# Another merge order for the two token streams of a four-layer gated decoder kernel

## The chip, the cores and the metric

One core of one Trainium2 chip. The metric is the device time of one execution in microseconds (us). TensorE does the matrix products and transposes, VectorE and ScalarE the elementwise work, GpSimd (POOL in the profile) a few elementwise steps and weight loads, SyncE (SP) the other transfers.

## What is computed

32 sequences of 64 tokens of 128 features pass through four layers, each a gated attention over a context and a gated feed-forward part, every part on the layer norm of x:

```python
x = x + tanh(g_xattn[0]) * L0_xattn(layernorm(x), ctx, mask, bias)   # a0: 16 heads, clamped q, k, v, softmax
x = x + tanh(g_ffn[0])   * L0_ffn(layernorm(x))                      # f0: 8 experts pick 16 tokens each
x = x + tanh(g_xattn[1]) * L1_xattn(layernorm(x), ctx)               # a1: 16 heads of 64, causal
x = x + tanh(g_ffn[1])   * L1_ffn(layernorm(x))                      # f1: int8 quantised product
x = x + tanh(g_xattn[2]) * L2_xattn(layernorm(x), ctx, mask)         # a2: squared relu in place of exp
x = x + tanh(g_ffn[2])   * L2_ffn(layernorm(x))                      # f2: 31 experts (top 3) and a shared one
x = x + tanh(g_xattn[3]) * L3_xattn(layernorm(x), ctx)               # a3: 16 heads, softmax
x = x + tanh(g_ffn[3])   * L3_ffn(layernorm(x))                      # f3: gate, up, down, all quantised to 4 bits in blocks of 16
```

## The kernel before

The 2048 tokens are four groups of 512, that is four tiles of 128. Two streams, stream 0 and stream 1 (`SLOTS`), take two groups each, one after the other: a stream does two turns, and in each the stages a0, f0, a1, f1, a2, f2, a3, f3 (`STAGES`) on its 512 tokens. Stream 1 has a stage `prep` ahead, which quantises weights. Each stream has SBUF buffers and four of the eight PSUM banks of its own. The streams share nothing but weights, constants and the engines.

For each engine each stage is written as a generator: the code between two `yield`s, a wait with the instructions behind it, is called a piece here. `weave` makes an engine's instruction list from the two streams' pieces by a table of digits, `ORDER`: digit 0 takes the next piece of stream 0, digit 1 the next one of stream 1. Within a stream the order is fixed; the table says only how the two are merged. As an engine works its list off in order, a piece that waits holds up everything behind it, the other stream's pieces too. TensorE has 1448 pieces (722 of stream 0), VectorE 1197 (565), ScalarE 886 (441), GpSimd 267 (121). SyncE's list isn't merged by a table.

What the stages do, as far as the change and the prediction need it:

- *Norm* (`norm`): VectorE takes moments (L855, L859), GpSimd the inverse root in six steps (L472 to L487), VectorE writes xn (L864), TensorE transposes it (L1442).
- *a0, a3* (`soft_tiles`, `soft_scores`, `turn_probs`, `values`): projections k (L1450), v (L1454), q (L1460); for each of the four tiles scores (L1515), row maxima and their subtraction on VectorE (L1368 and L1376 in a3), Exp on ScalarE (L614), transposes (L1469), a copy out (L588), values (L1477) and the division (L906); then a transpose (L1485), the out projection (L1493, L1501) and the addition into x (L871). a2 is the same with squares for Exp and scores at L1741.
- *f1*: ends on TensorE with L1727.
- *f2*: a router (L1766, a chain of small VectorE steps), then for each of 32 experts, up (L1773) with Gelu (L749), a broadcast of the gates (L1779), their product on VectorE (L1341), down (L1784); at the end the bias (L1809), a transpose (L1814) and L871.
- *f3*: VectorE quantises in chains of 16 dependent steps and a scaling (`quantise`, L927 to L977), once for xn (128x512) and twice for a pair of hidden tiles (128x1024); between them transposes, gate and up products (L1834 to L1843), Silu (L792), the product of the two (L1398), transposes of the result (L1863), down (L1849) and L871.

An addition L871 ends each stage but a1 and f1. Matmuls on float32 data show as two instructions each. ScalarE loads a table when it changes between Exp, Gelu and Silu.

Of the kernel before, what the change touches and what calls it, by code (L numbers as in the profile page):

```python
# [70 lines left out]
        "1111000000011111111111111111111110000111111000000111100000011111100011111100000001100000001000100000011111111111"  # L71
        "1110000001111111100000011111100000000111111000000001111101000001100111111101011101010100000000010100010000001111"
        "1111111111110000001111111000000111111111111",
    "act":
        "1100000010000000001000000000011011100111111001111001001111100011110000000010000000000000010000010000000000000001"
        "1100100100000100010000100001000000000111100011111110011000001111111111111111110111111100011110000001111101111000"
        "0111011111111000000000111110111111101111111000001001101001010000000000000000000000000011111111101001111010111110"
        "0000000100000010000001110010011011111111101010110111111010111111111101111100110111111111101100111111111100000100"
        "0000000000000110110101100000010100100000000101001000000000001000011110111110000100011110000100111100100000000000"
        "0001000010000000110000100011100000011101111111111111000011111111010111110000011011000111110111111000001111100001"  # L80
        "1110111111111110111110111100001110011110111000000100000000001100000011010011110100011111011110011111010100000000"
        "111110000001110000100110010011111111011111111111111111111110011011110111111111111111101100100111111111",
    "dve":
        "1100101111100001010101010101010101111110001010101000101010111111111101010001010101010100010101011111111010111111"
        "1101010011111001001011101110000001110101010111010101000011111111111111110011000011110111110100000101010101111111"
        "1111110000100100001111100011100001010110100101000000001111110001000111101000001000001111000001010101010101000001"
        "1110101010000000000000000000000000000011100000000111000001110000011100111001000100000001111111011011111110001001"
        "0101010000001000010001001011011001000100000001010001000111111111111110011011010000000010101000011111111011001101"
        "1101110100111011000001010000000000001011111000000101010101111000101010111110101000011111111100100101110111101100"
        "0000001010101010111010101111111100111000011011111111101100111111111110010000011111111111111111111101000111110011"  # L90
        "1111111110110100111100011111100001000000010000011001111111000111100011000000100010110110000000000000000100101110"
        "0110111011001101110011000000000000000000001110000011100011111100000111100010000000100111111111111111000001001111"
        "0010101111111111111111111111110100011011010000000000101010000111110111110000000000010101110110101111011001110100"
# [1860 lines left out]
```

## Time and profile before

| | us |
|---|---|
| three runs | 1172.23, 1161.24, 1169.2 |
| their median | 1169.2 |
| the profiled execution, device time | 1165.38 |
| its span, first to last instruction | 1163.4 |
| its mean granted clock of TensorE | 0.846 of full speed |
| TensorE busy | 918.7 |
| VectorE busy | 655.9 |
| ScalarE busy | 473.2 |
| GpSimd busy | 191.7 |

Times within the span are counted from its first instruction. A busy share is an average over stages that use the engines quite differently, so it has to be read by stretches. A granted clock of 1.00 is 2.4 GHz, one of 0.50 is 1.2 GHz; values between are stretches that hold both. In the timeline a line is one or more equal instructions in a row (x4), with start and duration, and in brackets how long the engine was idle before it and what ended that. Ends of matmuls are modelled. In the chain that ended last each line is a start, a duration and what ran.

### The profile page before, as it was taken

How to read it: one execution, taken by the hardware profiler on the slowest of the kernel's cores; microseconds unless marked ns; L12 is line 12 of the kernel's file. 1: busy time of each engine (PE TensorE's matmuls, PEld its weight loads, DVE VectorE, ACT ScalarE, POOL GpSimd, SP SyncE). 2: the span in 40 equal slices, each digit the busy share in tenths (PEclk: the TensorE clock that was granted, in tenths of full speed). 3: DMA queues.
4: the chain of work that ended last, by engine and by line, in shares of the span. 5: the costliest groups of instructions: out<-in, count | busy, mean ns of one | idle time of the engine just before them, and what ended most of it. 6: DMA issues, size and time to landing. Idle time of an engine off the chain costs nothing.

```text
span 1163.4 us, 17557 instructions
## 1 busy us (share of the span) xinstructions
PE 918.7 (79%) x6936; PEld 622.4 (53%) x6943; DVE 655.9 (56%) x1662; ACT 473.2 (41%) x738; POOL 191.7 (16%) x281
## 2 busy tenths in 40 slices
PE   2176889888889989996875779888889988996821
PEld 1164767766744465344563667766754465543611
DVE  4777653352353365748876695353354345337776
ACT  2031635445343453644422354445443545434411
POOL 3611221123210120001120122023210120001010
PEclk9976798989889988997665799998899957997655
DMA  6600000000000000000000000000000000000000
GB/s 203 244 10 1 10 2 2 1 2 3 1 2 0 1 10 1 1 1 19 1 1 0 10 1 2 1 2 1 1 1 1 1 1 1 1 1 1 1 9 9
DMA packets 10450, 16.25 MB, mean 14 GB/s; under 512 B 2849, under 2 KB 7778, under 8 KB 9858
## 3 DMA queue, kind: packets, MB, share of 16 engines
q0 software_dynamic: 2224, 10.04, 2.4%
q1 hardware_dynamic: 8146, 5.11, 1.7%
q8 instruction: 55, 0.90, 0.3%
q14 instruction: 25, 0.20, 0.1%
HBM read 14.09 MB, written 1.05 MB: 13 GB/s over the span
## 4 chain that ended last, share of the span: by engine, by line
PE 32%; DVE 14%; ACT 5%; POOL 4%; issue 2%; POOLq 0%; DVEq 0%; ACTq 0%
PE bank L1784 6%; PE bank L1773 5%; PE bank L1477 4%; PE bank L1501 2%; PE bank L1642 2%; PE bank L1779 1%; POOL rstd L475 1%; PE bank L1469 1%; PE bank L1515 1%; PE bank L1585 1%; DVE xn L864 1%; DVE stats L855 1%; DVE x L871 1%; PE bank L1685 1%; ACT pT L588 1%
## 5 line engine op out<-in xcount | busy, mean ns | idle before, releaser
L1341 DVE TENSOR_TENSOR pT<-bank,e 128x512 f32<-128x512 f32 x128 | 88.3, 690 | 126.4 <-PE bank L1779 119.3
L749 ACT ACTIVATE e<-bank,bu 128x512 f32<-128x512 f32 x128 | 87.3, 687 | 139.0 <-PE bank L1773 138.9
L1773 PE MATMUL bank<-xnT,wu 128*128 128x512 f32 x256 | 134.9, 611 | 1.0 <-ACT e L749 1.0
L1477 PE MATMUL bank<-vals,pT 128*128 128x36 f32 x768 | 117.1, 317 | 20.8 <-ACT pT L588 16.8
L1477 PEld LDWEIGHTS bank<-vals,pT 128*128 128x128 f32 x768 | 114.4, 235 | 33.5 <-ACT pT L588 18.4
L1784 PE MATMUL bank<-pT,wd 128*128 128x512 f32 x256 | 131.5, 594 | 0.3 <-DVE pT L1341 0.3
L472 POOL TENSOR_SCALAR ve<-mv 128x4 f32<-128x4 f32 x32 | 8.6, 268 | 534.7 <-DVE mv L859 534.1
L1469 PE MATMUL bank<-ident,e 128*128 128x128 f32 x384 | 66.1, 321 | 38.5 <-ACT e L614 24.0
L668 ACT ACTIVATE arena<-bank 128x512 f32<-128x512 f32 x96 | 56.8, 597 | 87.9 <-PE bank L1642 49.6
L588 ACT ACTIVATE pT<-bank 128x512 f32<-128x512 f32 x104 | 58.5, 596 | 62.5 <-PE bank L1469 61.4
L1469 PEld LDWEIGHTS bank<-ident,e 128*128 128x128 f32 x384 | 52.2, 166 | 57.0 <-ACT e L614 29.2
L1773 PEld LDWEIGHTS bank<-xnT,wu 128*128 128x128 f32 x256 | 48.9, 194 | 59.2 <-issue 56.6
L1784 PEld LDWEIGHTS bank<-pT,wd 128*128 128x128 f32 x256 | 48.4, 191 | 38.1 <-issue 33.1
L1515 PE MATMUL bank<-arena 32*64 32x256 f32 x512 | 52.2, 540 | 18.2 <-issue 10.0
L614 ACT ACTIVATE e<-e 128x1024 f32<-128x1024 f32 x32 | 33.8, 1056 | 75.4 <-POOL e L498 61.5
L515 POOL TENSOR_TENSOR e<-e,mask 128x1024 f32<-128x1024 f32 x16 | 37.8, 2362 | 159.6 <-ACT e L735 159.6
L588 ACT ACTIVATE arena<-bank 128x512 f32<-128x512 f32 x56 | 31.3, 597 | 51.6 <-PE bank L1669 21.0
L864 DVE TENSOR_SCALAR xn<-x,mv,rstd 128x128 f32<-128x128 f32 x128 | 35.6, 342 | 29.7 <-POOL rstd L487 29.4
L1779 PE MATMUL bank<-arena,sel 96*128 96x512 bf16 x128 | 49.4, 386 | 1.6 <-DVE pT L1341 1.5
L498 POOL TENSOR_TENSOR e<-e,tops 128x1024 f32<-128x1024 f32 x16 | 30.7, 1922 | 117.7 <-DVE tops L1097 106.7
L588 ACT ACTIVATE xnT<-bank 128x512 f32<-128x512 f32 x36 | 21.4, 596 | 67.4 <-PE bank L1442 41.8
L1442 PE MATMUL bank<-ident,xn 128*128 128x128 f32 x96 | 21.9, 333 | 31.5 <-DVE xn L864 31.5
(300 smaller groups left out, 1702.0 us busy)
## 6 DMA issues: line engine op xcount, KB each, us to landing
wu<-in_wu POOLq DMA_DIRECT2D x1, 1984.0 KB, 8.1
wd<-in_wd POOLq DMA_DIRECT2D x1, 1984.0 KB, 12.3
ctxT<-in_ctxT SPq DMA_DIRECT2D x4, 256.0 KB, 3.2
x<-in_x SPq DMA_DIRECT2D x4, 256.0 KB, 4.8
mask<-in_mask SPq DMA_DIRECT2D x8, 128.0 KB, 3.5
w1f<-in_w1f POOLq DMA_DIRECT2D x1, 1024.0 KB, 6.8
w2f<-in_w2f POOLq DMA_DIRECT2D x1, 1024.0 KB, 8.7
out<-x SPq DMA_DIRECT2D x4, 256.0 KB, 2.3
```

The lines of the kernel that those rows point to most:

```text
L515: g.tensor_tensor(u.e[:, t % 3, :].rearrange("p (h q) -> p h q", h=H), u.e[:, t % 3, :].rearrange("p (h q) -> p h q", h=H), u.mask2[:, t, ...
L588: act.activation(dst, c.bank(use)[:, :] if src is None else src, ACT.Copy).then_inc(c.takes(use), 1)
L668: act.activation(dst, c.bank(use)[:, :], ACT.Copy, scale=0.125 if what == "q" else 1.0).then_inc(c.takes(use), 1)
L749: act.activation(u.hb[:, e % 4, :], c.bank(f"up{e}")[:, :], ACT.Gelu, bias=bu2[:, e:e + 1]).then_inc(c.takes(f"up{e}"), 1)
L864: v.tensor_scalar(u.xn[:, t, :], x[:, t, :], u.mv[:, t, 0:1], u.rstd[:, 0, t:t + 1], ALU.subtract, ALU.mult).then_inc(c.sem("xn"), 1)
L1341: v.tensor_tensor(u.hg[:, e % 4, :], c.bank(use)[:, :], u.hb[:, e % 4, :], ALU.mult).then_inc(c.takes(use), 1)
L1469: i = turn(c.bank(use)[:, 128 * hh:128 * hh + 128], u.e[:, t % 3, at:at + 128], ident[:, :])
L1477: i = mm(c.bank(use)[:, 36 * hh:36 * hh + 36], u.pT[:, t % 2, 128 * hh:128 * hh + 128], u.vals[:, t, hh, :, :].rearrange("p b c -> p (b c) ...
L1515: last[i4 % 2] = mm(c.bank(f"s{t}{'ab'[i4 % 2]}")[64 * p:64 * p + 64, 256 * b:256 * b + 256], u.qs[rows, col:col + 64], u.kx[rows, :, col: ...
L1773: mm(c.bank(use)[:, :], wu2[:, e, :], u.xnT[:, :], start=True, stop=True).then_inc(c.fills(use), 1)
L1779: mm(c.bank(use)[:, :], sel[:, e:e + 1].to_broadcast([96, 128]), u.g3T[0:96, :], start=True, stop=True).then_inc(c.fills(use), 1)
L1784: mm(c.bank("acc")[:, :], wd2[:, e, :], u.hg[:, e % 4, :], start=e == 0, stop=False).then_inc(c.sem("down"), 1)
```

## The change

All four tables in `ORDER` are replaced by others of the same length with the same number of pieces of each stream. The old ones came from a single sweep of a planner that gave precedence to the stream with the longer way left; the new ones come from weights of the pieces fitted over the whole program with measured durations. No piece, instruction, wait or transfer is added, removed or altered. The lists of all four engines are the same at their beginning; up to the second turn most pieces move by fewer than ten places against the other stream, and from stream 1's second a2 on by up to 66.

The last lines of two of the tables:

```diff
 ORDER = {
...
     "dve":
...
-        "0110111011001101110011000000000000000000001110000011100011111100000111100010000000100111111111111111000001001111"
-        "0010101111111111111111111111110100011011010000000000101010000111110111110000000000010101110110101111011001110100"
-        "00000000010110100010111111111110111111111111111111111111111111111111111111111",
...
+        "0110111011001111100110000001110011100111011100111100101110111101111101111001111111100000110111111111111111111111"
+        "0100001100111000110010000000111110000000111111111111001111111001100001100000000000000101101001111111011110101010"
+        "10101010000001001010100111111111010101010101100000001010101010111111110111111",
     "pe":
...
-        "0001110001111011100011100001000000000000000000000001001000000000000000000000000000000000001100000000000000000000"
-        "0000111111000001000000011111000000000000000000011110001100111100001111110000011011001111000011110010111000001011"
-        "1000111111111111111000011011100111111111111111111111111111110011111111111111111111111111111111111111111111111111"
-        "11111111111111111111001111111111111111100001011100011111111111111110100000110111100001111111111111111111",
...
+        "0000011100011011111000100001000000000000000000000001001001110000000001111010001000000011111001110010000000011111"
+        "0000100001111100001000011000011000011001100000000000111101000111000000000000000100011100111111111111111111111111"
+        "1110001111111111111111111111111111111111111111111111111111111111111111111111111111111111111111111100000011101100"
+        "11110000111110001000110001111000111111000011010011100111100111111100000000111111110000000111111100001111",
 }
```

Walking the tables with the pieces of each stage gives the positions below: where the other stream stands, in pieces of its stage out of all (to within a piece), when a stage starts in TensorE's list; for three of them VectorE's list too.

| a stage starts | other stream, before | other stream, after |
|---|---|---|
| turn 1, a3 of stream 0 | a2 21/38 | a2 25/38 |
| turn 1, f2 of stream 1 | a3 18/38 | a3 12/38 |
| turn 1, f3 of stream 0 | f2 10/137 | f2 20/137 |
| turn 1, a3 of stream 1 (VectorE) | f3 44/60 | f3 60/60 |
| turn 2, a0 of stream 0 | a3 13/38 | a3 4/38 |
| turn 1, f3 of stream 1 | a0 15/37 | a0 26/37 |
| turn 2, a0 of stream 1 | f0 21/21 | f0 21/21 |
| turn 2, a2 of stream 1 | f2 42/137 | f2 42/137 |
| turn 2, a3 of stream 0 | a2 25/38 | f2 40/137 |
| turn 2, f2 of stream 1 | a3 12/38 | f2 102/137 |
| turn 2, f3 of stream 0 | f2 132/137 | a3 32/38 |
| turn 2, a3 of stream 1 | f3 1/19 | a3 12/38 |
| turn 2, f3 of stream 1 | f3 16/19 | f3 1/19 |
| the same (VectorE) | f3 54/60 | f3 18/60 |
| turn 2, end of stream 0 (VectorE) | f3 16/60 | f3 55/60 |

On ScalarE the same walk finds 39 changes between the function sets of Exp, Gelu, and Silu with Tanh before and 35 after; at the end of the new list every Exp of both a3 stands ahead of every Silu of both f3.

## Rows read from the trace of the kernel before

**Rows 1.** The page: busy time of each engine, and two rows of slices.
```profile
PE 918.7 (79%) x6936; PEld 622.4 (53%) x6943; DVE 655.9 (56%) x1662; ACT 473.2 (41%) x738; POOL 191.7 (16%) x281
...
PE   2176889888889989996875779888889988996821
...
PEclk9976798989889988997665799998899957997655
```

**Rows 2.** Busy time by stretch: length, then PE, PEld, DVE, ACT, POOL, granted clock, DMA.
```profile
403.00:453.00 50.00, 44.43 (x333) 32.35 (x334) 31.57 (x102) 25.86 (x40) 8.97 (x14) 0.81 0.02 6
...
875.00:953.00 78.00, 74.90 (x305) 39.36 (x303) 31.40 (x80) 36.13 (x62) 13.52 (x16) 0.86 0.00 1
...
931.00:953.00 22.00, 19.49 (x112) 14.48 (x104) 9.23 (x33) 10.08 (x18) 6.75 (x8) 0.58 0.00 1
...
1000.00:1040.00 40.00, 40.00 (x108) 17.84 (x107) 14.22 (x21) 14.41 (x22) 0.00 (x0) 1.00 0.00 0
...
1051.00:1108.00 57.00, 41.38 (x246) 28.14 (x248) 43.16 (x106) 25.26 (x33) 4.74 (x12) 0.70 0.00 1
...
1108.00:1160.70 52.70, 11.01 (x59) 5.62 (x60) 40.05 (x76) 6.93 (x11) 3.49 (x6) 0.53 0.02 5
...
525.00:661.00 136.00, 96.94 (x595) 71.76 (x597) 101.74 (x240) 44.30 (x66) 17.68 (x28) 0.64 0.02 5
```

**Rows 3.** Timeline of 1100 to 1163.4 us: VectorE in f3.
```profile
1120.69 0.74 DVE L871 SCALAR_TENSOR_TENSOR x<-bank,cgu,x 128x512 f32<-128x512 f32 x1
...
1138.56 1.22 DVE L972 TENSOR_TENSOR pT<-pT 128x1024 f32<-128x1024 f32 x1
```

**Rows 4.** The chain that ended last: matmuls by line and clock, and its end.
```profile
705.85 1.71 PE bank L1477 x16
...
930.07 1.09 PE bank L1741 x16
...
1065.39 1.98 PE bank L1515 x16
...
1087.33 1.91 PE bank L1469 x8
...
1090.00 3.60 PE bank L1477 x16
...
1156.59 0.62 PE bank L1863 x4
...
1159.89 0.75 DVE x L871
```

**Rows 5.** Timelines: first projection of stream 0's second turn, last addition of stream 1's first.
```profile
545.07 1.08 PE L1450 MATMUL bank<-ctxT,w 128*128 128x512 f32 x2
...
661.35 0.75 DVE L871 SCALAR_TENSOR_TENSOR x<-bank,cgu,x 128x512 f32<-128x512 f32 x1 [1.41 <-PE bank L1849]
```

**Rows 6.** Groups of 1000 to 1040 us: busy time, mean ns of one, idle before.
```profile
L1784 PE MATMUL bank<-pT,wd 128*128 128x512 f32 x42 | 21.5, 591 | 0.0
...
L1341 DVE TENSOR_TENSOR pT<-bank,e 128x512 f32<-128x512 f32 x21 | 14.5, 692 | 26.1 <-PE bank L1779 25.3 <-issue 0.7
```

**Rows 7.** Timelines of 873 to 985 us, at the seams of f1, a2 and f2.
```profile
874.72 0.39 PE L1727 MATMUL bank<-qrhs,arena 128*128 128x128 bf16 x4
...
892.21 1.02 PE L1450 MATMUL bank<-ctxT,w 128*128 128x512 f32 x2
...
926.56 1.51 PE L1784 MATMUL bank<-pT,wd 128*128 128x512 f32 x2
...
956.96 0.75 DVE L871 SCALAR_TENSOR_TENSOR x<-bank,tg,x 128x512 f32<-128x512 f32 x1 [2.90 <-PE bank L1501]
...
983.49 1.02 PE L1784 MATMUL bank<-pT,wd 128*128 128x512 f32 x2
```

**Rows 8.** Timeline of 1068 to 1078 us, ScalarE: a table load and what follows it.
```profile
1070.57 1.28 ACT L614 ACT_TABLE_LOAD   x1
1071.87 1.06 ACT L614 ACTIVATE e<-e 128x1024 f32<-128x1024 f32 x1
```

More of the change, by code:

```diff
@@ L70 @@
     "pool":
-        "1111000000011111111111111111111110000111111000000111100000011111100011111100000001100000001000100000011111111111"
-        "1110000001111111100000011111100000000111111000000001111101000001100111111101011101010100000000010100010000001111"
-        "1111111111110000001111111000000111111111111",
+        "1111000000011111111111111111111110000111111000000111100000011111100011111100000001100000000010100000011111111111"
+        "1111000000111111100000011111100000000001111110000001111101000001100110111111011111100000000000011000010000001111"
@@ L74 @@
+        "1111111111111111111000000111111000000111111",
     "act":
[L75 to L78, printed above, removed]
@@ new lines @@
+        "1100000010000000000100000000011011100111111001111001001111100011110000000001000000000000010000010000000000000001"
+        "1110000100000100000001000011000000000111100011111000011110001111111111111100011110110111110111100000000001111100"
+        "0011110111111100001111011110111111111111011100000000100110001000000100001000111100100000000111110111100111110101"
+        "0000000010000001111000000110000110111111111010110110111111101001111111101001100011111111110111100000111111111100"
+        "0001000000000011110011100000010010100000000101000010000000001001111100011110000000100001100001111111000001000000"
@@ new lines @@
+        "0000000001100000000011000111100001001101111111111111000011111111111111001111000011111011000011110000001111100001"
+        "1110111111111110111110111100001110011110111000000101110001010111101110110101111010111101001000010111010011101111"
+        "110111111111111111111111110001100100001001000000111111000000111111110000111111011111000011110001110011",
+    "dve":
+        "1100101111100001010101010101010101111110001010100001010101111111111010110000101001000010101011111110101111111110"
+        "1011101011100110010111011110000001111010101110101010000011111111111111110011000011101111101001000010110101111111"
+        "1111110000100100001111100011100000010010110101100000001111000110000001111000101000100000000100110100000011110110"
+        "1010111010101000000000000000000000000011100000111000111111000001110010001000001001111101011001010011111001010100"
+        "0101010100000010000100010010110110101000001000010010010101001101010000100000101001010001111110010100000111011000"
+        "0011101100000010111100011000111111100110000001100000000111100111111111111010101011100000101111111101010110101010"
+        "1010110000000011111111111111110110111000011011111111101100111111111111000001101111011111111110110001111001111110"
+        "1111110010111111111010011111100001000000011010000010111111000111100011000000100010110110000000000000000100101110"
+        "0110111011001111100110000001110011100111011100111100101110111101111101111001111111100000110111111111111111111111"
+        "0100001100111000110010000000111110000000111111111111001111111001100001100000000000000101101001111111011110101010"
+        "10101010000001001010100111111111010101010101100000001010101010111111110111111",
```

30 lines of the change are left out of this document (9 added, 21 removed).

## Prediction

> **What bounds the kernel now.** I read the page first, then stretches of the span, then the chain that ended last, then the order of instructions at the seams between stages.
>
> The page [rows 1] shows no engine that is full: TensorE 79%, VectorE 56%, ScalarE 41%. TensorE's share is a mean over stretches of two kinds. In the row of slices it is at 9 or above wherever a stream is in f2, and it falls where neither is, with the granted clock falling to 5 or 6 tenths in the same slices (22 to 25, and 37 to 40). The stretches [rows 2] price this. In 1000 to 1040 us TensorE is busy for 40.00 of 40 us at clock 1.00: stream 1 alone in f2. In 525 to 661 it is busy for 97 of 136 us at clock 0.64, while VectorE is busy for 102 of 136; there stream 1 does a3 and f3 and stream 0 the end of f3, a0 and f0. In 1108 to 1160.7 TensorE does 11 us of work and VectorE 40 of 52.7, at clock 0.53. So the time lies in two places that an order can change: the seam between the turns (525 to 661) and the end (875 on). In both, stages that are chains of small steps have little dense work beside them.
>
> The last 40 us have one stream. Stream 0's last addition into x starts at 1120.69 [rows 3]; stream 1's last starts at 1159.89 [rows 4]. In between the chain is f3's string of VectorE steps: 1.22 us for each 1024-column operation with two tensors [rows 3], one right behind the other: of the 52.7 us of that stretch VectorE is busy for 40 [rows 2].
>
> **The change part by part.** No instruction is added or removed, nor any wait or DMA; the position table in the section on the change says who comes beside whom. ScalarE's table loads alone change in number: walking both orders gives 39 and 35 switches between the sets of Exp, Gelu and Silu. I price the change by stretches.
>
> *Start to 525 us.* The lists differ by a few pieces only. Stream 1's a2 gets ahead of stream 0's f2 a little sooner, and more of stream 0's a3 falls under stream 1's f2, which has f3 under it as well. I take this with the next part.
>
> *The seam, 525 to 661 us.* Before, stream 1 has left f2 by 525 while stream 0 is still in f3, and stream 0's a0 begins at 545.07, 20 us later [rows 5]. After, f3 of stream 0 stands wholly ahead of stream 1's a3 in VectorE's list, that is under f2, where VectorE has room: it is busy for 14 of 40 us in 1000 to 1040 [rows 2]. Stream 0's a0 can then start some 19 us sooner. Bounds: no gain at all if stream 1's a3 and f3 alone set the seam's length (its last step starts at 661.35 [rows 5]); 19 us if VectorE's density stays (102 less 14 us for the f3 tail that moves away, at 0.75 of the time, is 117 us against 136). f2 is also made longer by the steps moved under it. VectorE's steps of f3 are up to 1.22 us, in the way of f2's multiplication of 0.69 us [rows 3, 6]; I allow 3 us. Since a3 of stream 1 and a0 of stream 0 now run side by side at a clock that was 0.64 already, I take half of the upper bound: **-9 us** (0 to -16 with the 3 us off).
>
> *The end, first part: from 875 us to the end of stream 1's f2.* Both lists agree up to here: f1 of stream 1 ends (L1727 at 874.72) and stream 0 stands in its eighth expert [rows 7]. Before, stream 0's f2 goes first: the k projection of stream 1's a2 comes 17 us later, at 892, and its last addition at 956.96, while stream 0's last matmul with wd is at 926.56 [rows 7]. Between them 931 to 953 has only a2 and a3 on TensorE at clock 0.58, and from that addition it takes until 983.49 before the first product with wd of stream 1's f2 runs [rows 7]; that f2 closes at 1052, where the next stretch of [rows 2] begins. After, that k projection comes right behind the eighth expert, 60 of f2's pieces are spread over the whole a2, and the two f2 meet. TensorE's work: an expert costs 40.0/21 = 1.90 us (x42 of L1784 in 40 us are two passes each, so 21 experts [rows 6]). 24 + 32 experts are left: 106.6 us. a2 of stream 1: four tiles of 1.1 + 1.7 us [rows 4] make 11, and I put 7 for its projections and turns: 18 us. The front of f2, the end of stream 0's f2 and the front of its a3: 14 us. Sum 138.6 us from 876 on, which gives 1015. Not covered are parts of a2's own chain (it has 45 us of TensorE work beside it, its own included, and I estimate the chain at 53, from 61 less the late steps) and of f2's start, whose router takes 26 us (956.96 to 983.49 [rows 7]) and has nine experts, 17 us, beside it. I add 10 us: 1025 against 1052, **-27 us** (-21 to -33).
>
> *The end, second part: until stream 1's a3 has been added.* Before, a3 of stream 1 has f3 of stream 0 beside it and takes from 1052 to 1108 [rows 2], TensorE busy for 41 of 57 us. After, it has stream 0's a3 from its first scores on: 26 of the 38 pieces. One tile costs TensorE 1.98 (scores) + 1.9 (transposes, taken as 1.0 at full clock) + 1.71 to 3.60 (values), the upper numbers in stretches of half clock [rows 4], so stream 0's part is 22 to 36 us and a whole a3 26 to 40. Both at full clock: 48 us and some 8 us uncovered at the ends, 56. Both at half: 76 + 4 = 80. Table loads help: before, three stand within 6 us in the chain of that stretch, one of them shown, 1.28 us each [rows 8]; after, all Exp of both a3 come before all Silu. I take 62 against 56, **+6 us** (0 to +24). The nearest rows with two attention stages side by side have clocks far apart: 0.81 in 403 to 453 and 0.58 in 931 to 953 [rows 2].
>
> The Trainium skill, "ScalarE: Activation LUTs", section "What ACT_TABLE_LOAD costs", gives about 1283 ns for the load and about 1380 ns more for a drain; four switches fewer would be 10.6 us by it. The trace shows 1.28 us and the next activation 0.02 us later [rows 8], so by the rows it is 5.1 us, of which the chain had 3.9.
>
> *The end, third part: f3.* Before, 52.7 us from stream 1's last addition of a3 to the end of the chain. After, the f3 of both streams alternate step by step, stream 0 about 18 of 60 VectorE pieces ahead. VectorE becomes the bound. One f3 holds 33 us of VectorE time: 40.0 us in 1108 to 1160.7, less some 7 of stream 0's, five of its 1024-column steps and the last addition [rows 2, 3]. Of stream 0's some 10 us are done when stream 1 starts; 23 + 33 = 56 us are left. With 5% for gaps, the last transposes and products (1156.59 to 1160.64, 4 us [rows 4]) and 2 us at the start it is 65: **+12 us** (+7 to +20). The low clock there costs little, TensorE being idle.
>
> **The sum.** -9 - 27 + 6 + 12 = -18 us. The profiled execution had 1165.38 us on the device with a span of 1163.4, so it would be 1147.4; it stands 3.8 us under the median of the three runs, 1169.2, and the forecast for the median is **1151 us**, 1.6% less. Adding the bounds crudely gives 1127 to 1186; they are hardly all at one end.
>
> **The rivals.**
> *Two attention stages together stay at half clock, and then f3 on f3 (slower).* For it: 931 to 953 has TensorE busy for 19.5 of 22 us and a granted clock of 0.58 [rows 2]; being busy did not keep 2.4 GHz there. Then the second part takes 80 and the third 72 us: -27 + 24 + 19 = +16, with the seam's gain +7, without it +16: 1176 to 1185. Against it: 403 to 453, also two attention stages, had 0.81. Without the seam's gain it decides once the second part is over 71 us, where the three terms add up to nothing.
> *The clock stays high because TensorE is never left waiting (much faster).* With two a3 there is nearly always a matmul ready; then the second part is 56 or less and, with a seam at its bound of -16, the sum is -16 - 27 + 0 + 10 = -33: 1136. For it: 875 to 953 holds 0.86 with a2 between f2's matmuls, and 403 to 453 holds 0.81. The Trainium skill, "TensorE: Matmul & The Clock Gate", section "What's actually happening", says that TensorE is throttled by default and that activity releases it; by that rule this rival would be right, and the row of 931 to 953 disagrees with it as far as busy time is activity.
> *The gain is only moved (no change).* The seam's length is stream 1's own chain of a3 and f3, 136 us before, and the end's gain of 27 us in f2 is eaten by 8 to 10 us more in each of the last two parts: 0 - 27 + 12 + 16 = +1, or -5 with a little of the seam: 1164 to 1170. For it: work is only moved, and VectorE's 66 us for two f3 can't be hidden under anything once both f2 are over. Before, stream 0's f3 was under a3.
>
> **How the numbers follow.** Forecast 0.45 (its own range 1141 to 1160), moved only 0.25, clock stays high 0.17, slower 0.13. A measurement of this kernel can tell about 1%: faster means under 1157.5. That takes three quarters of the forecast and all of the fast rival: 0.51. Slower, over 1181, takes most of the slow rival: 0.11. The rest, 0.38, is no change. The range from 1132 to 1176 leaves out about 2 in 10: a part of the fast rival, most of the slow one and some of the edges.
>
> **What would show it.** In the changed kernel's profile: stream 0's a0 of the second turn starts within some 5 us of the end of stream 1's first f2, and the seam from there to the next k projection of stream 1 is under 130 us. The second f2 of stream 1 ends about 130 us before the end rather than 111, since more is left behind it. ScalarE has 34 table loads instead of 38. VectorE is busy for over 85% of the last 60 us, and both outputs are sent within some 5 us of each other. The forecast is wrong if the stretch with both a3 is over 70 us or its clock under 0.65, if f3 on f3 leaves gaps of more than 10%, or if the seam keeps its 136 us.

## The result, and the profile after

| | before | changed |
|---|---|---|
| median, us | 1167.2 (1161.2 to 1172.2, 4 runs) | 1108.3 (1103.2 to 1113.7, 4 runs) |
| ratio to before | 1 | 0.950, 95% interval 0.943 to 0.957 |
| profiled execution, span | 1163.4 | 1103.9 |
| mean granted clock | 0.846 | 0.859 |

The change is 5% faster, 59 us. The forecast was 1151 (1132 to 1176): the direction was right, the size a third of what came, and the time lies outside the range. In five further executions on another occasion the changed kernel took 1109.6 us, ratio 0.950 (0.947 to 0.953).

The page of the changed kernel, beside [rows 1]: busy time per engine, then TensorE and its clock in 40 slices.

```profile
PE 880.6 (80%) x6939; PEld 596.4 (54%) x6943; DVE 650.8 (59%) x1662; ACT 467.8 (42%) x734; POOL 189.3 (17%) x281
...
PE   2176798888879998998697578987889999989622
...
PEclk8556699998889987899785599999999999999755
```

The same instructions took TensorE 38 us less (918.7 before). The row of the clock stands at 9 from slice 24 to slice 37; before it fell to 5 and 7 in slices 33 and 34 [rows 1]. In a second trace of the changed kernel (r1_change_again below) TensorE is busy for 888.1 us, 31 less than before, and its row of the clock is this:

```profile
PEclk9975699999889987899785599999899999999555
```

Slices 2 and 3 have 9 and 7 there and 5 and 5 above, with the same instructions in the same order, so a clock read from one trace is not fixed by the order alone. The same stretches as in [rows 2], changed kernel: seam, then up to the end of stream 1's second f1, where its second a2 follows at once, then the three parts of the end (columns as there).

```profile
519.00:640.00 121.00, 87.35 (x594) 65.34 (x594) 92.33 (x224) 44.58 (x66) 16.02 (x28) 0.70 0.02 5
...
640.00:851.00 211.00, 180.77 (x2139) 140.95 (x2140) 114.22 (x315) 101.80 (x172) 49.63 (x64) 0.97 0.01 3
...
851.00:984.00 133.00, 132.66 (x521) 64.75 (x520) 59.88 (x150) 62.69 (x101) 15.62 (x22) 1.00 0.00 1
984.00:1037.50 53.50, 46.68 (x408) 36.39 (x400) 38.57 (x100) 23.72 (x34) 4.12 (x12) 0.88 0.01 1
1037.50:1103.90 66.40, 17.79 (x89) 8.24 (x88) 56.57 (x112) 12.75 (x19) 2.82 (x6) 0.53 0.03 8
```

The three parts of the end and the stretch ahead of them in the kernel before, cut where the same stages end:

```profile
661.00:875.00 214.00, 183.08 (x2145) 143.33 (x2143) 114.77 (x316) 102.76 (x174) 49.01 (x64) 0.95 0.01 3
...
876.00:1052.00 176.00, 167.90 (x698) 90.09 (x696) 74.33 (x186) 76.26 (x116) 15.80 (x23) 0.88 0.00 1
1052.00:1108.00 56.00, 40.38 (x245) 27.95 (x246) 42.56 (x100) 25.26 (x33) 4.51 (x11) 0.70 0.00 1
1108.00:1163.40 55.40, 11.01 (x59) 5.62 (x60) 40.05 (x76) 6.93 (x11) 3.49 (x6) 0.53 0.03 10
```

Put side by side, in us of the span:

| stretch | before | forecast | changed |
|---|---|---|---|
| start to the end of stream 1's first f2 | 525 | 525 | 519 |
| seam, to stream 1's a0 of turn 2 | 136 | 127 | 121 |
| to the end of its second f1 | 214 | 214 | 211 |
| end, part 1, to the end of its second f2 | 176 | 149 | 133 |
| part 2, to the addition of its a3 | 56 | 62 | 53.5 |
| part 3, f3 on f3 | 55.4 | 67.4 | 66.4 |

Before, 1 us lies between 875 and 876, outside the rows. The second trace of the changed kernel has 520.5, 121.5, 210.5, 133, 55.5 and 67.2 us for the six.

The places named in [rows 5] and [rows 7], in the changed kernel's timeline (start, length, engine, line):

```profile
519.33 1.02 PE L1450 MATMUL bank<-ctxT,w 128*128 128x512 f32 x2
...
525.17 1.08 PE L1450 MATMUL bank<-ctxT,w 128*128 128x512 f32 x2
...
525.78 0.74 DVE L871 SCALAR_TENSOR_TENSOR x<-bank,cgu,x 128x512 f32<-128x512 f32 x1
...
640.43 0.75 DVE L871 SCALAR_TENSOR_TENSOR x<-bank,cgu,x 128x512 f32<-128x512 f32 x1 [2.33 <-PE bank L1849]
...
852.18 0.59 PE L1450 MATMUL bank<-ctxT,w 128*128 128x512 f32 x1
...
982.23 1.12 PE L1809 MATMUL bank<-arena,bd 32*128 32x512 f32 x2
```

They are stream 1's k projection of the first a3, the k projection of stream 0's second a0 (20 us earlier than in [rows 5]), the last addition of stream 0's f3, the last addition of stream 1's f3, its k projection of the second a2, and the bias product that closes its second f2.

### The profile page after: what moved, and what is told of

Its sections match the earlier page's. It is cut to its first block, busy times and chain, and to the rows that moved or that the text cites. A ratio compares the mean times of both kernels' runs of the same rounds, so it can differ in the third digit from the quotient of the medians.

```text
span 1103.9 us, 17553 instructions
## 1 busy us (share of the span) xinstructions
PE 880.6 (80%) x6939; PEld 596.4 (54%) x6943; DVE 650.8 (59%) x1662; ACT 467.8 (42%) x734; POOL 189.3 (17%) x281
## 4 chain that ended last, share of the span: by engine, by line
PE 61%; DVE 19%; ACT 9%; issue 5%; POOL 4%; DMA 1%; SPq 1%; POOLq 0%; DVEq 0%; ACTq 0%
PE bank L1773 9%; PE bank L1784 9%; PE bank L1477 8%; PE bank L1642 4%; PE bank L1515 3%; PE bank L1469 3%; PE bank L1655 3%; PE bank L1779 2%; PE bank L1501 2%; PE bank L1685 2%; PE bank L1637 2%; ACT pT L588 2%; PE bank L1585 2%; PE bank L1669 2%; POOL rstd L475 2%
## 5 line engine op out<-in xcount | busy, mean ns | idle before, releaser
L1784 PE MATMUL bank<-pT,wd 128*128 128x512 f32 x256 | 132.1, 597 | 0.5 <-ACT e L735 0.5
L1477 PEld LDWEIGHTS bank<-vals,pT 128*128 128x128 f32 x768 | 106.9, 222 | 27.7 <-ACT pT L588 16.4
L1477 PE MATMUL bank<-vals,pT 128*128 128x36 f32 x768 | 109.0, 304 | 15.1 <-ACT pT L588 13.6
L1469 PE MATMUL bank<-ident,e 128*128 128x128 f32 x384 | 64.5, 316 | 24.8 <-ACT e L614 19.1
L1784 PEld LDWEIGHTS bank<-pT,wd 128*128 128x128 f32 x256 | 48.4, 192 | 40.4 <-issue 32.3
L1515 PE MATMUL bank<-arena 32*64 32x256 f32 x512 | 47.6, 500 | 24.2 <-issue 12.3
L588 ACT ACTIVATE arena<-bank 128x512 f32<-128x512 f32 x56 | 31.5, 596 | 49.5 <-PE bank L1669 21.6
L1197 DVE TENSOR_REDUCE tops<-bank 128x8 f32<-128x512 f32 x32 | 22.0, 689 | 43.8 <-PE bank L1655 43.8
L506 POOL TENSOR_TENSOR e<-e,sums 128x1024 f32<-128x1024 f32 x16 | 30.5, 1910 | 97.2 <-DVE sums L1216 97.2
```

Source lines behind the costliest of these rows:

```text
L588: act.activation(dst, c.bank(use)[:, :] if src is None else src, ACT.Copy).then_inc(c.takes(use), 1)
L1469: i = turn(c.bank(use)[:, 128 * hh:128 * hh + 128], u.e[:, t % 3, at:at + 128], ident[:, :])
L1477: i = mm(c.bank(use)[:, 36 * hh:36 * hh + 36], u.pT[:, t % 2, 128 * hh:128 * hh + 128], u.vals[:, t, hh, :, :].rearrange("p b c -> p (b c) ...
L1515: last[i4 % 2] = mm(c.bank(f"s{t}{'ab'[i4 % 2]}")[64 * p:64 * p + 64, 256 * b:256 * b + 256], u.qs[rows, col:col + 64], u.kx[rows, :, col: ...
L1784: mm(c.bank("acc")[:, :], wd2[:, e, :], u.hg[:, e % 4, :], start=e == 0, stop=False).then_inc(c.sem("down"), 1)
```

## The experiments

Every kernel but the last three (c1 to c3) computes with the same instructions as the two kernels above, in other orders. Each diff is cut to one pair of lines of TensorE's table; the tables of the other engines were changed with it.

**The two halves of the change apart.** The old tables up to stream 1's second a2 and the new ones from there, and the other way round.

```diff
 # e1_old_then_new_end, against the kernel before
-        "0001110001111011100011100001000000000000000000000001001000000000000000000000000000000000001100000000000000000000"
+        "0001110001111011100011100001000000000000000000000001001001110000000001111010001000000011111001110010000000011111"
 # e2_new_then_old_end, against the changed kernel
-        "0000011100011011111000100001000000000000000000000001001001110000000001111010001000000011111001110010000000011111"
+        "0000011100011011111000100001000000000000000000000001001000000000000000000000000000000000001100000000000000000000"
```

> All four lists as before up to the piece at which stream 1's second a2 begins, from there as in the changed kernel. Theory A (the gain of 59 us is the sum of two separate gains, some 21 to 24 us up to 875 us and some 35 us after it): about 1131 us, ratio to before 0.970. Rival B (the two hang together: the new end pays only if the streams arrive there as the new table lets them, or most of the gain lies in the seam): above 1145 us, ratio over 0.98.

> The opposite half: lists as in the changed kernel up to stream 1's second a2, from there as before. Theory A: about 1143 us, ratio to before 0.980, and the seam (first k projection of stream 1's second turn) at about 640 us as in the changed kernel. Rival B: within 0.5% of before, or, if the seam were most of the gain, below 1125 us.

Measured: 1139.0 us (ratio 0.974, 0.973 to 0.976) and 1136.9 us (0.973, 0.970 to 0.975). The gains, 29.4 and 31.5 us, add up to 60.9 against 58.9 for the whole change: the halves are independent, as theory A has it, though it expected 1131 and 1143. Both gains are three times and more what I had given them (the end -9, everything ahead of it -9). The stretches of the end, first of e1, then of e2:

```profile
879.00:1012.00 133.00, 132.67 (x521) 64.51 (x518) 59.88 (x150) 62.37 (x101) 15.57 (x22) 1.00 0.00 1
1012.00:1069.00 57.00, 50.03 (x388) 38.32 (x386) 37.26 (x98) 24.04 (x34) 4.10 (x12) 0.81 0.00 1
1069.00:1137.00 68.00, 19.52 (x105) 9.76 (x104) 57.86 (x115) 12.75 (x19) 2.81 (x6) 0.53 0.03 8
```

```profile
855.00:1028.00 173.00, 164.08 (x703) 88.65 (x701) 77.42 (x187) 77.48 (x118) 17.02 (x24) 0.91 0.00 1
1028.00:1080.00 52.00, 37.44 (x222) 25.38 (x225) 41.32 (x99) 24.67 (x32) 3.39 (x11) 0.70 0.00 1
1080.00:1138.30 58.30, 13.70 (x85) 7.91 (x82) 41.36 (x77) 6.93 (x11) 3.49 (x6) 0.53 0.03 9
```

Part 1 takes 133 us with the new end, whatever came before, and 173 to 176 with the old one.

**Which step of the end brings it.** e3 keeps the early a2, and then puts stream 0 first: its a3 and f3 run under stream 1's f2, and stream 1's a3 and f3 are alone at the end. e4 delays the a2 behind stream 0's f2, and from there lets stream 1 go first. The pairs of the change are lost by that too: walking its tables, stream 1's f2 starts beside piece 33 of the 38 of stream 0's a3 (12 before), and neither both a3 nor both f3 meet.

```diff
 # e3_new_a2_then_s0_first, against the changed kernel
-        "0000100001111100001000011000011000011001100000000000111101000111000000000000000100011100111111111111111111111111"
+        "0000100001111100001000011000011000011001000000000000000000000000000000000001000001111100010101000000000000100000"
 # e4_late_a2, against the changed kernel
-        "0000011100011011111000100001000000000000000000000001001001110000000001111010001000000011111001110010000000011111"
+        "0000011100011011111000100001000000000000000000000001000000000111100000000000000000000000000000000000000000000000"
```

> As the changed kernel until stream 1's second a2 has ended, so a2 is early; from there wherever both streams have a piece ready stream 0's goes first, which puts a3 of stream 0 under stream 1's f2 and f3 of stream 0 beside a3 of stream 1, as before the change, with stream 1's f3 alone at the end. Theory A (the early a2 is most of the gain at the end, the new pairing of a3 with a3 and f3 with f3 is worth little): within 12 us of the changed kernel, 1108 to 1120 us. Rival C (the pairing is the gain, since two a3 side by side keep TensorE's clock up and the Exp and Silu tables apart): 1125 us or more, with a granted clock under 0.75 in the stretch of stream 1's a3.

> As the changed kernel up to stream 1's second a2, then stream 0's f2 goes ahead of that a2 (late, as before the change), and after it stream 1 goes first. Theory A: the late a2 alone costs some 20 to 27 us, so about 1130 us. Rival C: it costs little, under 10 us, because the a2 runs beside a3 of stream 0 instead of beside f2: below 1118 us.

Measured: e3 1133.6 us (0.970, 0.968 to 0.972), 25 above the change, which is rival C's case; e4 1151.4 us (0.985, 0.983 to 0.987), 43 above it, and so neither theory's (about 1130, under 1118). The end of e3 (its early a2, then all of part 1, then parts 2 and 3), and of e4:

```profile
853.00:897.00 44.00, 43.67 (x229) 23.08 (x227) 18.61 (x49) 25.24 (x46) 11.46 (x10) 1.00 0.00 1
853.00:1027.00 174.00, 160.87 (x731) 83.15 (x730) 100.55 (x243) 91.30 (x133) 17.21 (x28) 0.97 0.00 1
1027.00:1080.00 53.00, 39.65 (x216) 28.11 (x218) 22.28 (x51) 16.75 (x24) 2.05 (x6) 0.59 0.02 6
1080.00:1134.50 54.50, 10.64 (x65) 5.78 (x62) 34.52 (x69) 7.02 (x10) 2.05 (x6) 0.53 0.02 5
```

```profile
849.00:1041.00 192.00, 175.50 (x707) 95.52 (x705) 81.89 (x208) 72.11 (x114) 17.68 (x28) 0.85 0.00 1
...
927.00:950.00 23.00, 22.22 (x144) 19.20 (x145) 9.94 (x27) 7.82 (x12) 2.36 (x1) 0.57 0.00 1
...
1041.00:1091.00 50.00, 38.29 (x216) 26.67 (x220) 36.14 (x81) 22.03 (x31) 2.06 (x6) 0.69 0.00 1
```

An early a2 alone is worth little: in e3 it ran at full clock (the 44 us of the first line), but with both a3 apart the end is 281.5 us long against 287.4 before, and e3 is only 3 us faster than e2, which has the same tables ahead of the end and the old end. The two together are what pays: with both a3 and both f3 side by side, some 28 us of TensorE work (160.9 in e3's part 1, 132.7 in the changed kernel's), most of stream 0's a3 and its f3, leave part 1 for parts 2 and 3, where TensorE has idle time. There its busy time grows by only 14 us (50.3 in e3, 64.5 in the changed kernel), as stream 1's a3 runs at 0.88 in place of 0.59. So the pairing of like stages is worth 25 us; how much of it is the two a3 and how much the two f3, no run separates. That the early a2 is what makes the pairing possible is argued and not shown, since no run pairs them with a late a2. e4 doesn't price the a2 alone: its last addition comes 103 us after stream 1's f1, where it came after 82 before and after 77 in e2, and e2, with its late a2, is 29 us above the change and not 43.

**Stream 0's f3 under f2.** e5 moves all of stream 0's first f3 behind stream 1's f2. e6 leaves it there and lets stream 1 go first in the seam, from its a3 on.

```diff
 # e5_f3_not_under_f2, against the changed kernel
-        "1000001100111100001111110000011011001111000000111110110001000000001000111001111100011011111111111111111111111111"
+        "1000001100111100001111110000011011001111010000000001001011000100001010010001111111111111111111111111111111111111"
 # e6_seam_s1_first, against the changed kernel
-        "1111111111011000111111101110111110101111111111111111111111111111110110000011011111111111111111111111111111111100"
+        "1111111111011000111111101110111110101111111111111111111111111111110110000011011111111111111111111111111111111110"
```

> As the changed kernel up to stream 1's first f2 and from stream 1's second turn on; in between stream 1 goes ahead of stream 0's first f3, which so falls behind that f2 and beside a3 of stream 1. Theory A (the gain of the first seam is that f3 of stream 0 runs under the TensorE work of f2 instead of behind it): the seam's gain is lost and more, since here the whole f3 (some 60 us) moves out while f2 gets only some 10 us shorter: 1140 us or more, seam ending (k projection of stream 1's second turn) at 670 us or later. Rival D (the place of f3 matters little, the seam's gain is from how a3, f3 and a0 are interleaved behind f2): under 1125 us.

> As the changed kernel, with f3 of stream 0 under f2; only from stream 1's first a3 to the end of that turn stream 1's pieces go first wherever both streams have one ready, before stream 0's a0 and f0. Theory A (both chains, a3 and f3 of stream 1 and a0 and f0 of stream 0, are equally long in the seam, so that the order inside it is worth little once f3 of stream 0 is under f2): 1108 to 1118 us. Rival E (stream 0's chain alone sets the seam's end, as its start 20 us earlier suggests): it is delayed by each piece let past, 1120 us or more.

Measured: e5 1167.8 us (1.001, 1.000 to 1.003): the whole gain of the change is gone. e6 1115.7 us (0.960, 0.956 to 0.964). Their seams, e5 and then e6:

```profile
511.00:697.00 186.00, 114.55 (x655) 81.53 (x651) 123.53 (x291) 55.57 (x78) 17.42 (x34) 0.58 0.01 3
```

```profile
516.00:648.00 132.00, 95.29 (x599) 69.33 (x599) 92.45 (x225) 45.72 (x67) 15.77 (x28) 0.67 0.02 5
```

With none of the 60 VectorE pieces of that f3 under f2 the seam takes 186 us, with 44 of them 136 [rows 2], with all 60 it takes 121: about 1 us for each piece. Its end moves from 697 to 661 and 640 us. My bound for the 16 pieces was 19 us, and I halved it because stream 1's own chain might set the seam's length. e6 asks that question, and with stream 1 in front the seam is 132 us, not shorter; the time is within 1% of the change, as theory A has it. The end of e3 gives the stronger answer, as stream 1's a3 and f3 run there with stream 0 over after 8 us:

```profile
1027.73 1.02 PE L1450 MATMUL bank<-ctxT,w 128*128 128x512 f32 x2
...
1034.99 0.75 DVE L871 SCALAR_TENSOR_TENSOR x<-bank,cgu,x 128x512 f32<-128x512 f32 x1 [2.69 <-PE bank L1849]
...
1130.55 0.75 DVE L871 SCALAR_TENSOR_TENSOR x<-bank,cgu,x 128x512 f32<-128x512 f32 x1 [3.37 <-PE bank L1849]
```

They take 104 us, from the k projection to the end of the last addition, where the seam takes 121. So stream 1's chain doesn't set the seam's length by itself. That the two chains are equally long after the change isn't shown: no run has stream 0's alone.

**Can the same pairing be had for less?** Five kernels keep the change's structure and move single pieces, by a replay of the pieces' recorded durations and waits. One diff stands for them.

```diff
 # b3_searched, against the changed kernel
-        "0000110000000001000000000000100000000001111000011111100000011011110111011100011100011100110001110000110000000110"
+        "1000000000000000101000000000100000000001111010010111100000011101101011111100011100111001001010110010100000000001"
```

> The changed kernel's tables with many single pieces moved a few places, in all four tables, with the same pairing of stages (f3 of stream 0 under f2, a3 beside a3 and f3 beside f3 at the end) and the same stage positions to within some pieces, aimed at pieces that stand ready behind a waiting piece of the other stream. If such waits still cost much in the changed kernel: 1050 to 1095 us. If the pairing of stages is what decides and the places of single pieces are worth little: 1103 to 1113 us.

> A second table of the same kind as b1_searched, reached from another start: the same expectations, 1050 to 1095 us or 1103 to 1113 us; if the two differ from each other by over 2%, what single pieces do is not understood.

Measured: 1125.0 us (0.966, 0.964 to 0.968) and 1123.5 us (0.964, 0.963 to 0.966). Both theories missed: 15 and 17 us above the change. The next two were placed with the clock followed in the replay:

> The tables of the changed kernel with single pieces moved, on every engine (the stages meet as in the change: second a2 of stream 1 inside f2 of stream 0, both a3 together, both f3 together). The places come from replaying the pieces' durations and waits, those of the change and of all the runs before this one, with the granted clock followed as well. Theory A: the durations and waits of the records are enough to place single pieces; then the time is 1070 to 1095 us, the last stretch with both f3 under 62 us, and the seam between the turns under 115 us. Rival B: the replay can't see what decides between orders this close (the two earlier attempts missed by 30 us and more and ended 15 us above the change); then it lands anywhere between 1100 and 1130 us, with the seam at 120 us or more.

> A second, separately found set of places of the same kind. Theory A: 1072 to 1097 us. Rival B: 1100 to 1130 us, and the two sets differ from one another by 10 us or more although the replay puts them within 3 us.

Measured: 1101.3 us (0.941, 0.937 to 0.946) and 1108.6 us (0.948, 0.944 to 0.951): rival B both times, though b3 is near its lower edge and the two differ by 7 us, not by 10 or more. Read by stretches b3 is worse than the change in one place and better in two:

```profile
521.00:648.00 127.00, 90.11 (x598) 64.35 (x598) 97.99 (x230) 45.82 (x67) 15.81 (x28) 0.69 0.02 5
648.00:987.00 339.00, 317.73 (x2680) 204.59 (x2680) 180.67 (x473) 168.52 (x276) 65.17 (x86) 0.98 0.01 2
987.00:1100.60 113.60, 60.36 (x464) 41.87 (x464) 90.17 (x204) 35.13 (x52) 6.92 (x18) 0.71 0.02 5
```

127 us for the seam against 121, but 339 against 344 and 113.6 against 119.9 after it. So its second half was put behind the change's first:

> The changed kernel's tables up to stream 1's first piece of the second turn's a0, and from there those of b3_searched (same pairing, single pieces elsewhere). Read by stretches, the change reaches that piece at 640 us against 648 in b3_searched, and b3_searched takes 452.6 us from there to its span's end against 463.9. Theory A: stretches on either side of the seam are independent, as the old and new halves were; then the span is 640 + 453 = 1093 and the time 1090 to 1098 us, 1% under the change. Rival B: the gain of b3_searched's second half was given to it by what its later seam had already finished of stream 0; then the time is 1100 to 1108 us, the same as the change and b3_searched.

> The changed kernel itself once more, on the same chip as b5_change_then_b3, so that the two can be compared within 1%. Expected: 1105 to 1112 us, and the same stretches as before: turn 2 of stream 1 begins at 640 us, its f1 ends at 850, its f2 at 983.

Measured: 1092.8 us (0.937, 0.933 to 0.940), and the changed kernel beside it 1109.6 us (0.950, 0.947 to 0.953). Theory A: the span is 1089.1 against 1093 forecast. This version beats both kernels, 6.3% under before and 1.5% under the change.

```profile
519.00:640.00 121.00, 87.64 (x599) 65.13 (x600) 91.89 (x229) 43.93 (x65) 16.12 (x29) 0.70 0.02 6
...
832.00:974.00 142.00, 140.20 (x552) 66.00 (x550) 65.70 (x160) 67.71 (x108) 15.60 (x22) 1.00 0.00 1
974.00:1021.00 47.00, 42.26 (x365) 33.27 (x366) 31.32 (x88) 22.93 (x33) 4.12 (x12) 0.94 0.01 1
1021.00:1089.10 68.10, 19.53 (x108) 9.62 (x104) 58.82 (x117) 12.54 (x19) 2.82 (x6) 0.55 0.03 8
```

Two stretches measured in other kernels, joined, gave the span within 4 us, where the replays of whole orders had missed all of their ranges.

**Why the clock is high.** The stretch with two attention stages had clock 0.58 before [rows 2] and 0.57 in e4, where TensorE is busy for 22.2 of 23 us; in the changed kernel both a3 together have 0.88 at 46.7 of 53.5, and 0.84 in its second trace. So busy time does not tell. What TensorE does there, by line (count, busy us, mean ns), first of 931 to 953 before, then the same 64 value matmuls of the whole a2, before (892 to 953) and changed (851 to 895):

```profile
L1477 PE MATMUL bank<-vals,pT 128*128 128x36 f32 x48 | 8.9, 360 | 0.7 <-ACT e L735 0.7
```

```profile
L1477 PE MATMUL bank<-vals,pT 128*128 128x36 f32 x64 | 10.9, 339 | 1.3 <-ACT e L735 1.3
```

```profile
L1477 PE MATMUL bank<-vals,pT 128*128 128x36 f32 x64 | 7.6, 275 | 0.1
```

The value matmuls stream 36 columns each. c1 adds a matmul of 512 columns ahead of each tile's eight, in the kernel before; c2 adds four more of the 36-column ones instead; c3 is c1's edit in b5. The results are unchanged, since the value matmuls overwrite the bank.

```diff
 # c1_dense_before, against the kernel before (c3: against b5)
             def values(u, c, t):
...
                 pe.wait_ge(*c.clear(use))
+                if c.name == "a3" or c.turn:
+                    mm(c.bank(use)[:, :], ident[:, :], wu2[:, 0:4, :].rearrange("p e n -> p (e n)"), start=True, stop=True)
                 for hh in range(8):
 # c2_thin_before, against the kernel before
-                for hh in range(8):
+                for hh in (list(range(4)) if c.name == "a3" or c.turn else []) + list(range(8)):
```

> The kernel before, with its old tables; ahead of each tile's eight value matmuls (36 columns each) in a3 of the first turn and in a0, a2 and a3 of the second, one matmul of 512 columns more is issued into the same bank, of constants, which the value matmuls then overwrite: 32 of them, some 1.0 us each at full clock, 33 us of TensorE time in all. Theory D (the clock in the attention stages is low because their TensorE time is mostly narrow matmuls; wide ones raise it): the granted clock of stream 1's a2 beside stream 0's a3, 0.58 at 97 to 89% busy in the kernels so far, comes above 0.8, the value matmuls there take 0.28 us instead of 0.41, the stretch with a3 of stream 1 comes above 0.85 from 0.70, and the time stays within 10 us of before or falls, in spite of the 33 us. Rival E (the clock there follows something that the work ahead of the stretch decides): the clock stays at 0.58 and 0.70 there and the time grows by 15 to 33 us.

> As c1_dense_before, but in place of each added 512-column matmul the first four value matmuls are issued twice (36 columns each, 128 in all, 0.28 us each at full clock, 36 us of TensorE time). Theory D: as much more busy time does nothing for the clock: 0.55 to 0.62 in the same stretch, the value matmuls stay at 0.41 us, and the time grows by 15 to 45 us. Rival F (busy time of any kind raises the clock): as theory D says of c1_dense_before.

> b5_change_then_b3 with the same 32 added 512-column matmuls. In its last stretches the clock is at 0.94 (both a3) and 1.00 (a2 inside f2) already, in the seam at 0.70. Theory D: it gains in the seam at most (0.70 to 0.85 or so there) and pays 1 us for each added matmul where TensorE is full: 1090 to 1110 us. Rival E: nothing gained, 1105 to 1125 us.

Measured: c1 1175.6 us (1.007, 1.003 to 1.011), c2 1198.5 us (1.026, 1.023 to 1.029), c3 1101.9 us (0.944, 0.942 to 0.946). The stretch that answers to 931 to 953 of [rows 2], then stream 1's second a3, in c1; the same two in c2; seam and part 2 of c3:

```profile
943.00:965.00 22.00, 19.31 (x110) 13.31 (x110) 10.95 (x32) 10.05 (x18) 6.77 (x8) 0.77 0.00 1
...
1071.00:1122.00 51.00, 35.89 (x224) 22.22 (x228) 40.82 (x98) 24.62 (x32) 3.67 (x11) 0.80 0.00 1
```

```profile
956.00:982.00 26.00, 23.99 (x128) 19.06 (x127) 8.77 (x32) 9.48 (x17) 6.78 (x8) 0.57 0.00 1
...
1087.00:1137.00 50.00, 36.81 (x244) 25.52 (x246) 39.23 (x90) 24.57 (x32) 3.71 (x11) 0.76 0.00 1
```

```profile
514.00:634.00 120.00, 86.98 (x609) 62.47 (x610) 93.00 (x225) 44.63 (x66) 16.02 (x28) 0.77 0.02 5
...
983.00:1031.00 48.00, 44.73 (x366) 32.90 (x368) 30.04 (x81) 22.15 (x32) 4.13 (x12) 1.00 0.00 1
```

In that stretch c1 has 0.77 and the kernel before 0.58 at nearly the same busy share (88 and 89%), and its length stays at 22 us though it holds 5.0 us of added matmuls; c2, with narrow ones added, has 0.57, busy for 92%, and takes 26 us. That alone doesn't show what the wide ones do. e2 has the old tables there and no added matmul, and in the stretch that answers to it (a2's last scores 7 us in) its clock is 0.69:

```profile
908.00:930.00 22.00, 18.80 (x126) 13.92 (x126) 11.69 (x34) 11.43 (x21) 7.08 (x8) 0.69 0.00 1
```

The times and the clock of whole executions carry more. c1 is 23 us faster than c2. The mean granted clock of an execution is 0.842 to 0.870 in c1, 0.826 to 0.856 before and 0.817 to 0.842 in c2, with medians of 0.854, 0.831 and 0.823; in c3 it is 0.896 to 0.902, where b5 has 0.866 to 0.890. So wide matmuls raised the clock, and narrow ones that were to take as long at full clock (36 us against 33) did not: theory D in kind. All three times lie in its ranges, but its clocks were missed: I had expected over 0.8 and 0.85 in the two stretches of c1, and in the second one c2 rose nearly as much as c1 (0.76 and 0.80, where [rows 2] have 0.70 for it), which D doesn't give. As a lever it is worth nothing: c1 is 0.7% slower than before, and c3 9 us slower than b5. c3's seam ends 3 us sooner than b5's (last addition at 634.7, against 637.9), but from there to the end of its second f2, with TensorE busy for 94% of the time, it takes 11 us more (to 981.2, against 973.3).

The Trainium skill, "TensorE: Matmul & The Clock Gate", section "What's actually happening", says that activity releases the throttle. Part 1 of the changed kernel agrees (1.00, busy for 132.7 of 133 us); e4's stretch (0.57, 22.2 of 23 us) and c2's (0.57, 92%) don't, if activity is read as busy time in the records.

What stays open: how much of the clock in part 2 of the changed kernel is due to both a3 feeding TensorE at once (more wide scores and transposes between the value matmuls), and how much to its coming straight from 89 us of f2 at full clock. e3's part 2 also comes straight from f2 and has 0.59 with one a3 alone, TensorE busy for 39.7 of 53 us, which speaks for the first; no run separates them fully. The share of value matmuls doesn't settle it either: they take 12.7 of 39.7 busy us in e3's part 2 and 15.7 of 46.7 in the changed kernel's. And two attention stages side by side had anything from 0.57 (e4) over 0.81 [rows 2] to 0.94 (b5).

## Why the prediction was right or wrong

What failed are sizes, of four terms of the sum: the start, put at nothing (6 us missed), the seam, halved for a reason that doesn't hold (6), part 1, with idle time and work that weren't there (16), and part 2, moved to half clock (9). The parts that follow take them one by one.

**What bounds the kernel: right.** Both places named, the seam and the end, are where the time went, 21 us with the 6 ahead of it and 35 us; 3 more lie between. The slices with a low clock were misnumbered: in [rows 1] those of the seam are 19 to 23, and not 22 to 25.

**Start to 525: a gain missed, -6.** I priced it at nothing since the lists differ by a few pieces. The last addition of stream 1's a2 ahead of f2 comes at 420.3 us where it came at 429.9, and its f2, with all of f3 under it, takes only 3 to 4 us longer, as I had allowed. That f2's addition is at 526.2 before and at 520.1 after; it is at 517.5 to 523.8 in the other runs that keep these tables (r1, e2, e3, e4, e6, b5) and at 532.7 in e1, so the gain is real and known to a few us.

**The seam: mis-sized, -9 forecast, -15 measured.** The working gave 19 less 3; halving it was the error. The reason for halving, that stream 1's chain alone sets the seam, fell with e6 and above all with the end of e3, where that chain takes 104 us. The clock there rose a little (0.64 to 0.70) instead of being a limit.

**End, part 1: mis-sized, -27 forecast, -43 measured.** The sum was 138.6 us of TensorE work and 10 us not covered. Measured are 132.7 and 0.3. The change against before is then 8.1 less 0.3 us of idle time and 35 us of TensorE time (167.9 less 132.7). 13 of these moved to parts 2 and 3 (51.4 before, 64.5 after). The other 22 are gone, with no instruction removed, and parts 1 and 2 ran at 1.00 and 0.88 where they had 0.88 and 0.70. The first term: 57 experts (114 records of L1784, two each) at my 1.90 us are 108 us, so a2 and the fronts took 24, not 32. Of those 32 I had put 7 for a2's projections and turns and 14 for the fronts without a row for them, and there the miss lies: the four tiles, put at 11, took 7.6 (values) and 2.8 (scores). The second term: I counted a chain of 53 us against 45 of cover, but pieces of f2 lie between all of its steps, and a2 took 46 us in all, from 852.2 to the end of its addition at 897.9. Leaving idle time in a stretch where two f2 meet was the wrong default.

**End, part 2: mis-sized, +6 forecast, -3 measured.** The term "both at full clock: 48 us and some 8 uncovered, 56" is what came: 46.7 and 6.8. I moved off it by 6 us for half clock, from the row of 931 to 953. That row shows a stretch in which value matmuls of 36 columns take 8.9 of 19.5 busy us, where part 2 has 15.7 of 46.7; and e2, with the same tables there, has 0.69 in its place. One stretch of 22 us was no measure for two attention stages.

**End, part 3: right.** +12 forecast (67.4 us), 66.4 measured, and VectorE busy for 56.6 of them where I had reckoned 56. It idles for 9.8 us in all, which was in the sum.

**Table loads: right**, 34 against 38 at 1.28 us; nothing in the stretches shows their 5 us as a gain of their own.

**The rivals.** "Two attention stages together stay at half clock" didn't happen (0.88). "The gain is only moved" is refuted by e1 and e2. "The clock stays high" has the mechanism of the end, and the time nearest to the result, but with the seam at its bound of -16 and part 1 at my -27 it stopped at 1136. The error common to all is that no case had part 1 below 143 us, although TensorE's own work, 139 us by my own sum, allowed it; the crude sum of all lower bounds was 1127. The crude sum of the upper ones was wrong: 0 - 21 + 24 + 20 gives 1192, and not 1186. In "the gain is only moved" the terms +12 and +16 are 6 and 4 us above my own, or 12 and 16 above before, and not the "8 to 10 us" of its text.

**The signs I named.** Stream 0's a0 starts at 525.2, 5 us after the last addition of stream 1's f2 at 520.1 (some 5 forecast); the seam is 121 us (under 130); VectorE is busy for 52.5 of the last 60 us, 87.5% (over 85%). Two failed: the second f2 ends 120 us before the end, not 130, as part 2 was shorter; and the outputs leave 9.3 us apart, not within 5 (before, the last additions lay 39 apart):

```profile
L449 SPq DMA_DIRECT2D out<-x x2: 372/372/373, 1091.9 to 1101.2; - x2
```

## What to carry to other kernels

With two streams on one core, price a pairing by what each engine still has free in the stretch where the work lands, and let the idle time of a dense stage go to zero as a bound of the range. Here a VectorE chain belonged under the stage that fills TensorE (1 us for each piece moved, 57 us for a whole f3), and like stages with gaps of TensorE side by side (25 us). Stretches on either side of a seam added up to within a few us both times that it was tried (e1 and e2; b5), so halves of two orders can be measured apart and joined, which was more reliable than a replay of the whole order.

## What the runs showed of the hardware

TensorE's granted clock doesn't follow its busy time in the records. A stretch busy for 22.2 of 23 us, mostly with matmuls of 36 columns, had 0.57; one busy for 46.7 of 53.5 had 0.88. Nor do the instructions of a stretch settle it: 22 us of a2 and a3 had 0.58 before and 0.69 in e2. Over whole executions 32 added matmuls of 512 columns went with a median of 0.854 and 128 added ones of 36 columns with 0.823, against 0.831 without either. A 36-column matmul took 275 ns (mean) beside f2 at clock 1.00, and 360 ns in the stretch at 0.58. So narrow matmuls moved into a stage that ran at full clock got cheaper; over the whole kernel they make up 8 us (117.1 to 109.0) of the fall of TensorE's busy time from 918.7 to 880.6 us, with no instruction removed.
